# Transfers of a non-local block through scratch memory, and a new order of work in a chain of attention units

### Which function is being tuned?

```python
def _block(x, H, W, shift, mask, ...):
    h = layernorm(x, n1g, n1b)            # then a roll by -shift, and windows of 64 tokens
    q, k, v = (qkv[0] * SCALE, qkv[1], qkv[2])
    attn = jnp.einsum('bhnd,bhmd->bhnm', q, k) + bias[None]      # + mask in the second block
    attn = jax.nn.softmax(attn, axis=-1)
    o = jnp.einsum('bhnm,bhmd->bhnd', attn, v) @ pw + pb         # then back to the image
    x = shortcut + o
    h2 = layernorm(x, n2g, n2b)
    return x + (jax.nn.gelu(h2 @ f1w + f1b, approximate=False) @ f2w + f2b)
```

```python
f = jnp.einsum('bnc,bcm->bnm', theta, xf)            # 1024 x 1024 scores of 32 channels
y = jnp.einsum('bnm,bmo->bno', jax.nn.softmax(f, axis=-1), g_x)
W_y = jnp.einsum('oi,bihw->bohw', Wz, y) + bz[None, :, None, None]
return W_y + x
```

### What does the change do?

In the last stage, half of the operand transfers (images 1 and 3) go through scratch memory in DRAM (`split_rows`): the sync queue writes four copies of high or low parts and then loads all 96 rows of an operand in one transfer. Images 0 and 2 are still copied directly, left operands from GpSimd's queue and right ones from the sync queue. The added tokens go through `token_rows` and are loaded with one transfer for each part instead of four; a part's store is one or two transfers instead of four. Shift rows stand earlier in the queue.

In the attention chain: on TensorE `project(u - 2)` stands elsewhere in turns 0 and 3, and in turn 2 `denominators` and `values` come ahead of the wait for the MLP's residual; the spread of a unit whose keys VectorE shares is signalled in two parts (`a_kb`); ScalarE makes the masked queries of an early unit (`max_queries`) before its exponentials, and the GELU before `sums_copy`; the split of the second block's bias (`bias_high`, `bias_low`) is done in unit 2 instead of 6; `residual` calls on VectorE and `normalise` calls on GpSimd stand elsewhere.

```diff
@@ -271,6 +271,7 @@
         n_left = sem("n_left")
+        n_kept, n_tokens = [[sem(f"{n}{h}") for h in range(HALVES)] for n in ("n_kept", "n_tokens")]
         n_xq = [sem(f"n_xq{u}") for u in range(HALVES * IMGS)]
@@ -626,8 +627,9 @@
                     pe.wait_ge(s_bk0[b], 32)
+                if at == (1 if keys_by_vector(u) else 2):
+                    pe.wait_ge(a_kb, 2 * u + 2)
                 if at == 2:
-                    pe.wait_ge(a_kb, 2 * u + 2)
                     if keys_by_vector(u):
@@ -727,30 +729,36 @@
                     exp_scores(u, third=lambda: contract(pe, blk, pair))
-                    pe.wait_ge(s_mres[pair], blk + 1)
                 elif early:
...
+                if k == 2:
+                    denominators(u - 1)
+                    values(u + 1)
+                    pe.wait_ge(s_mres[pair], blk + 1)
                 max_scores(u + 1, 0)
+                if k == 0:
+                    pe.wait_ge(a_qx, u + 2)
+                    project(u - 2)
                 max_scores(u + 1, 1)
...
                     denominators(u - 1)
-                    pe.wait_ge(a_qx, u + 2)
-                    project(u - 2)
                     values(u + 1)
...
                     max_scores(u + 1, 2)
+                    pe.wait_ge(a_qx, u + 2)
+                    project(u - 2)
                     sums(u)
...
                     max_scores(u + 1, 3)
-                else:
+                elif k != 2:
                     values(u + 1)
-                    if u + 2 < TOTAL and k != 2:
+                    if u + 2 < TOTAL:
                         queries_keys(u + 2, True)
@@ -770,7 +778,7 @@
                     expand(pe, blk, pair)
-                elif u >= 2:
+                elif u >= 2 and not early:
                     if k == 2 and more:
@@ -859,11 +867,10 @@
                     keys(u + 1)
+                    max_queries(u + 1)
                 for i in range(IMGS):
...
                         logs_pairs(act, n, pair)
-                    if i == 2 and next_early:
-                        max_queries(u + 1)
                     exps(u, i)
@@ -871,12 +878,12 @@
                     sums_logs(u - 1)
-                    if k == 0:
+                    if k == 0 or next_early:
                         invert_sums(u - 1)
...
                     keys(u + 2)
-                if u > 0 and k != 0:
+                if u > 0 and k != 0 and not next_early:
                     invert_sums(u - 1)
@@ -886,14 +893,15 @@
                     squares(act, 3, pair)
-                sums_copy(u)
                 if k == 1:
...
                         gelu(act, blk, pair, f)
+                sums_copy(u)
+                if k == 1:
                     table(EXP_AND_LN)
...
                     deviations(act, 3, pair)
-                if u == UNITS0 - 2:
+                if u == 2:
                     bias_high(act, 1)
@@ -967,7 +975,7 @@
                     residual(dve, u - 2)
-                elif k != 2 and u >= 3:
+                elif k is None and u >= 3 or k == 0 and u == PAIR or k == 3:
                     residual(dve, u - 3)
@@ -981,10 +989,12 @@
                     maxima(u + 1, at)
+                    if k == 3 and blk == 0 and at == 2:
+                        residual(dve, u - 2)
                 max_spread(u + 1)
...
                     ahead(1)
-                if u == UNITS0 - 2:
+                if u == 2:
                     bias_low(dve, 1)
@@ -1011,12 +1021,12 @@
                 after(pool, a_ots, done["out"])
-                for a in range(1 if shared else 2):
-                    r = slice(64 * a, 64 * a + 64)
+                for a, w, count in ((0, 0, 1), (0, 1, 1)) if shared else ((0, 0, 2), (1, 0, 2)):
+                    r, ws = slice(64 * a, 64 * a + 64), slice(w, w + count)
                     nc.gpsimd.tensor_tensor(
-                        pairs(kbx, b, a)[r], k32[r, b].unsqueeze(2).broadcast_to([64, 2, NH, WTOK]),
-                        head8[r].unsqueeze(1).unsqueeze(3).broadcast_to([64, 2, NH, WTOK]), ALU.mult)\
-                        .then_inc(a_kb, 2 if shared else 1)
+                        pairs(kbx, b, a)[r, ws], k32[r, b, ws].unsqueeze(2).broadcast_to([64, count, NH, WTOK]),
+                        head8[r].unsqueeze(1).unsqueeze(3).broadcast_to([64, count, NH, WTOK]), ALU.mult)\
+                        .then_inc(a_kb, 1)
                 done["spread"] += 2
@@ -1036,10 +1046,11 @@
                 if k == 3 and UNITS0 - 1 <= u < TOTAL - 1:
+                    normalise(u - 2)
                     stage(u + 1)
+                    spread(u + 1)
                     stage(u + 2)
-                    normalise(u - 2)
-                    spread(u + 1)
+                    normalise(u - 1)
                     stage(u + 3)
@@ -1048,7 +1059,7 @@
                 else:
-                    if u >= 2:
+                    if u >= 2 and done["out"] < u - 1:
                         normalise(u - 2)
@@ -1271,9 +1282,10 @@
                 if s == 0:
-                    pe.wait_ge(n_ops[i], OPERANDS if i != 2 else OPERANDS // 2)
-                    if i == 2:
-                        pe.wait_ge(n_left, OPERANDS // 2)
+                    pe.wait_ge(n_zero, 2 * IMGS)
+                    pe.wait_ge(n_ops[i], 16 * 2 if i % 2 else DIRECT // 2)
+                    if i % 2 == 0:
+                        pe.wait_ge(n_left, DIRECT // 2 * (i // 2 + 1))
                 if m < 2:
@@ -1374,7 +1386,7 @@
-            return 16 * QUAD * (u // 2)
+            return 16 * (1, 2)[u % 2] * (u // 2)
@@ -1409,7 +1421,7 @@
                 dve.wait_ge(n_tmp, u + 1)
-                dve.wait_ge(n_xq[u], 16 * QUAD)
+                dve.wait_ge(n_xq[u], 16)
                 dve.wait_ge(n_out[u % 2], stored(u))
@@ -1479,29 +1491,56 @@
                 pool.wait_ge(n_tmp, u + 1)
-                pool.wait_ge(n_xq[u], 16 * QUAD)
+                pool.wait_ge(n_xq[u], 16)
                 after(pool, n_out[u % 2], stored(u))
...
-        OPERANDS = 12 * 16
+        DIRECT = 12 * 16
+        SLOTS = 4
         ROWS = P // SIDE
-
-        def operand_rows(queue, i, tiles, loaded):
+        split_rows = nc.dram_tensor("split_rows", [HALVES, SLOTS, 2, C, TOK], F32, kind="Internal").ap()
+        token_rows = nc.dram_tensor("token_rows", [HALVES, 2, C, TOK], F32, kind="Internal").ap()
+        LEFT = (lop, ((0, hi4), (2, hi4)), ((1, lo4),))
+        RIGHT_SIDE = (rop, ((0, hi4), (1, hi4)), ((2, lo4),))
+
+        def direct_rows(queue, i, side, loaded):
             h, j = divmod(i, 2)
-            for dst, parts in tiles:
-                for n, part in enumerate(parts):
+            dst, high, low = side
+            for arrived, parts in ((n_hi, high), (n_lo, low)):
+                queue.wait_ge(arrived, h + 1)
+                for n, part in parts:
                     for s in range(2):
...
-        LEFT, RIGHT_SIDE = ((lop, (hi4, lo4, hi4)),), ((rop, (hi4, hi4, lo4)),)
-
         def nl_sync(sp):
+            def by_image(rows):
+
+                return rows.rearrange("j c (s t) -> s (j c) t", s=2)
+
+            def keep_high(h):
+                sp.wait_ge(n_hi, h + 1)
+                for slot in (0, 1, 3):
+                    sp.dma_start(by_image(split_rows[h, slot]), half_cols(hi4, h).bitcast(F32)).then_inc(n_kept[h], 16)
+
+            def keep_low(h):
+                sp.wait_ge(n_lo, h + 1)
+                sp.dma_start(by_image(split_rows[h, 2]), half_cols(lo4, h).bitcast(F32)).then_inc(n_kept[h], 16)
+
+            def keep_tokens(h):
+                sp.dma_start(by_image(token_rows[h]), half_cols(xb, h)).then_inc(n_tokens[h], 16)
+
+            def operands(i):
+                h, j = divmod(i, 2)
+                sp.wait_ge(n_kept[h], 16 * SLOTS)
+                for dst, first in ((lop, 1), (rop, 0)):
+                    sp.dma_start(dst[0:3 * C, i].bitcast(F32), split_rows[h, first:first + 3, j]).then_inc(n_ops[i], 16)
+
             def shift_row(u):
@@ -1511,28 +1550,35 @@
                 (h, j), s = divmod(u // 2, 2), u % 2
-                r = slice(64 * s + C * j, 64 * s + C * j + C)
-                for q in range(QUAD):
-                    sp.dma_start(xq[C * q:C * q + C, u, :], half_cols(xb, h)[r, q * P:(q + 1) * P]).then_inc(n_xq[u], 16)
+                sp.wait_ge(n_tokens[h], 16)
+                sp.dma_start(xq[:, u, :], token_rows[h, j, :, s * HALF:(s + 1) * HALF].rearrange("c (q t) -> q c t", q=QUAD))\
+                    .then_inc(n_xq[u], 16)
...
                 sp.wait_ge(n_res, u + 1)
-                for q in range(QUAD):
-                    y = (u % 2 * HALF // SIDE + ROWS * q + SHIFT) % SIDE
-                    sp.dma_start(out[u // 2, :, y:y + ROWS, :], res[C * q:C * q + C, u % 2]).then_inc(n_out[u % 2], 16)
-
-            sp.wait_ge(n_lo, 1)
-            sp.wait_ge(n_zero, 2 * IMGS)
-            for i in range(2):
-                operand_rows(sp, i, LEFT + RIGHT_SIDE, n_ops[i])
```

(35 more changed lines are left out.)

### What did one profiled run look like?

One profiled execution on the slowest core, in us unless ns is written; L12 is line 12 of the kernel. 1 busy time (PEld: TensorE's weight loads), 2 busy tenths in 40 slices (PEclk: granted clock), 3 DMA queues, 4 the chain that ended last, 5 costly groups with the idle time before them and its releaser, 6 DMA issues.

```text
span 283.6 us, 8148 instructions; the slowest of 8 cores (276.0 to 283.6 us)
## 1 busy us (share of the span) xinstructions
PE 223.8 (79%) x3234; PEld 123.6 (44%) x3234; DVE 157.1 (55%) x300; ACT 170.1 (60%) x417; POOL 110.3 (39%) x148
## 2 busy tenths in 40 slices
PE   1878999979886679889679884679899892199981
PEld 1346566654443535535445441444335461146430
DVE  2138788754844666635665752372666782068222
ACT  1365789857975575975766990322657681067780
POOL 5123678774672375396375462020024110011111
PEclk9975899999999799999999999595599998569997
DMA  7428000000033011000011003420004131100000
GB/s 162 122 55 209 1 5 3 2 2 2 3 76 76 2 37 39 5 2 2 2 38 42 3 0 86 103 55 21 2 0 99 31 96 28 28 14 7 10 14 19
DMA packets 8709, 10.68 MB, mean 38 GB/s; under 512 B 2336, under 2 KB 4544, under 8 KB 8672
## 3 DMA queue, kind: packets, MB, share of 16 engines
q1 hardware_dynamic: 8000, 8.98, 13.1%
q10 hardware_dynamic: 480, 0.79, 1.4%
q0 software_dynamic: 192, 0.39, 0.6%
HBM read 2.80 MB, written 0.52 MB: 12 GB/s over the span
## 4 chain that ended last, share of the span: by engine, by line
PE 58%; SPq 11%; ACT 11%; DVE 7%; issue 6%; DMA 4%; POOL 1%; ACTq 0%; DVEq 0%; POOLq 0%
PE ps L1267 9%; SPq L1499 6%; PE ps L664 5%; PE ps L634 5%; PE ps L1320 5%; PE ps L646 4%; PE ps L678 4%; SPq L1516 3%; PE ps L440 3%; PE ps L657 3%; DMA xa<-x_dram 2%; PE ps L684 2%; DVE m L1384 2%; PE ps L606 2%; PE ps L616 2%
## 5 line engine op out<-in xcount | busy, mean ns | idle before, releaser
L1016 POOL TENSOR_TENSOR kbx<-k,cst 64x1024 fp32r<-64x1024 f32 x29 | 57.1, 1968 | 44.9 <-ACT k L792 25.8
L1384 DVE TENSOR_REDUCE m<-ps 128x1 f32<-128x512 f32 x64 | 41.5, 679 | 43.6 <-PE ps L1267 43.6
L1267 PE MATMUL ps<-rop,lop 127*128 127x512 f32 (+1 forms) x128 | 45.9, 478 | 21.0 <-DMA rop<-cr 11.4
L943 DVE TENSOR_REDUCE mneg<-ps 128x8 f32<-128x512 f32 x64 | 41.9, 686 | 29.6 <-PE ps L634 29.4
L1466 ACT ACTIVATE ex<-ps 128x512 f32<-128x512 f32 x64 | 34.9, 601 | 20.5 <-PE ps L1267 20.4
L807 ACT ACTIVATE ex<-ps 128x512 f32<-128x512 f32 x64 | 33.9, 599 | 21.3 <-PE ps L664 21.2
L1267 PEld LDWEIGHTS ps<-rop,lop 127*128 127x128 f32 (+1 forms) x128 | 25.2, 216 | 38.8 <-DMA rop<-cr 11.9
L634 PE MATMUL ps<-kbx,qm 128*128 128x512 f32 x64 | 25.7, 474 | 7.2 <-ACT qm L801 3.8
L1480 POOL TENSOR_TENSOR tmp<-nd,rcp 128x128 f32<-128x128 f32 x7 | 3.2, 459 | 53.6 <-DVE rcp L1400 53.6
L935 DVE SCALAR_TENSOR_TENSOR qx<-ps,folds,cst 128x512 f32<-128x512 f32 x32 | 22.4, 742 | 0.1
L664 PE MATMUL ps<-bst,keyhot 128*128 128x512 f32 x64 | 21.6, 443 | 0.0
(11 more groups left out here) (138 smaller groups left out, 335.3 us busy)
## 6 DMA issues: line engine op xcount, KB each, us to landing
kbx<-byr SPq DMA_DIRECT2D x4, 256.0 KB, 3.6
kbx<-bmq SPq DMA_DIRECT2D x4, 256.0 KB, 3.2
kbx<-bmq SPq DMA_DIRECT2D x8, 128.0 KB, 2.5
rop<-hi SPq DMA_DIRECT2D x16, 64.0 KB, 2.0
lop<-hi SPq DMA_DIRECT2D x12, 64.0 KB, 2.0
xa<-x_dram ACTq DMA_DIRECT2D x4, 128.0 KB, 6.7
byk<-biases_dram SPq DMA_DIRECT2D x4, 128.0 KB, 6.1
rop<-lo SPq DMA_DIRECT2D x8, 64.0 KB, 2.0
```

Source lines behind the costliest of these rows:

```text
L943: nc.vector.tensor_reduce(mneg[:, u % 2, NH * t:NH * t + NH], ps[:, 2 + at % 2, :].rearrange("p (h m) -> p h m", h=NH), AX_X, ALU.max, neg ...
L1016: nc.gpsimd.tensor_tensor(pairs(kbx, b, a)[r], k32[r, b].unsqueeze(2).broadcast_to([64, 2, NH, WTOK]), head8[r].unsqueeze(1).unsqueeze(3). ...
L1267: return nc.tensor.matmul(out, lhs[:, i, nb * P:(nb + 1) * P], rhs[:, i, h * HALF:(h + 1) * HALF], start=True, stop=True)
L1384: nc.vector.tensor_reduce(m16[:, i % 2, nb, half:half + 1], max_bank(m), AX_X, ALU.max).then_inc(n_red, 1)
```

### How long did it take before?

| | |
|---|---|
| time, median of 3 runs | 283.5 us (283.28 to 285.01) |
| the profiled execution | 285.35 us, span of its slowest core 283.6 us (others 276.0 to 279.5) |
| TensorE busy | 223.8 us, 79% of the span |
| ScalarE, VectorE, GpSimd busy | 60%, 55%, 39% |
| chain that ended last, by engine | PE 58%, sync queue 11%, ScalarE 11%, VectorE 7%, issue 6%, DMA 4% |
| sync queue's lines in the chain | L1499 (operand rows) 6%, L1516 (residual tokens) 3% |

### What happened to the run time?

The edit cost 8.2% of the run time.

| | median us | fewest to most | ratio to the kernel before, 95% interval |
|---|---|---|---|
| before | 284.25 | 283.28 to 286.26 | |
| changed | 307.87 | 307.0 to 308.85 | 1.082 [1.075, 1.090] |

A forecast was written before the change was run, and what follows sets the result against it. The prediction took TensorE in the last stage to be held by the sync engine's transfer queue, not arithmetic. Gains of 20 us there and 2 us in the attention units gave 283.5 - 22 = 261.5 us, predicted as 262, range 256 to 269 us.

The forecast's parts named there:

- The sync engine's queue holds TensorE in the last stage: Last stage: 12 operand transfers and 16 residual copies, 17 us, precede image 2's shift row; TensorE waits 11.4 us.
- The new queue needs 11 issues or 7 us ahead of that row: Last stage, before image 2's shift row: 5 scratch writes, 2 operand loads, 4 copies; the 11.4 us wait should vanish.
- It ends slower if a half's write and the load behind it take over 15 us: Last stage: loads of images 1 and 3 stall scores twice by some 10 us, giving 287 us; chance of slower 0.02.
- The last stage gains 20 us (11.4 + 4 + 1.6 + 1.2 + 2): Last stage: image 2's shift row, first scores' wait, another operand wait, last store and clock; 20 us, all on the chain.
- the first three terms: Last stage waits: 11.4 us for image 2's shift row, 4 of 6.4 us before first scores, another 1.6 us.
- The 1.2 us for the last part's store: End of last stage: the last part's store needs 2 issues instead of 4, saving 1.2 us.
- The 2 us for the clock: TensorE after the long last-stage wait: a shorter pause keeps the clock and gives back perhaps 2 us.
- The reordered units gain 2 us: Attention units, 143 us: reordering fills waits but pushes other work back, for a gain of 2 us.
- The reason given, shorter waits for masked queries: Attention units: reordering can fill TensorE's two waits for masked queries, 3.8 us, and some shorter ones.
- The chance of 0.95 for faster: Whole kernel: chance 0.95 that the change makes it faster by over 1%.

### Why was the prediction wrong?

The forecast was 262 us, faster by 22 us; the kernel took 307.9 us, slower by 24 us. The main cause is the shape of the transfers through scratch memory. Each of the writes has 2 entries in its outermost dimension and each operand load 3, and they ran on about 2 and 3 of the core's 16 DMA engines: 53 and 68 GB/s. With the same bytes through DRAM in the same order, but 128 rows outermost in the writes and 32 in the loads, the engines moved 274 GB/s while it wrote (some direct copies among them), and the kernel took 259.5 us. So 48.4 us are the price of the narrow transfers in this order of the queue. The writes carry most of it: with only the writes wide the kernel took 267.3 us, with only the loads wide 291.5 us. With each narrow write cut into two of 64 rows, at the old addresses, it took 267.7 us, so the layout in DRAM isn't the cause.

The Trainium skill has the rule for this, in "DMA: Bandwidth & Descriptors", section "Why a DMA increments its semaphore by 16 and not by 1": a copy is given the largest number of engines up to 16 that divides the slowest dimension of both its sides. For 2 and 128 entries that is 2, for 3 and 96 it is 3. The trace agrees, with 2.2 and 2.9 engines busy, and with 128 rows on both sides it shows 14 busy where the rule gives 16.

Point by point:

- The sync engine's queue holds TensorE in the last stage, with 28 issues of 0.62 us, 17 us, ahead of the shift row of image 2: right in kind. There were 32: the store of the first part, 4 issues and 1.97 us, stood ahead of that row too, and from the first issue to the row passed 20.4 us. The kernel before waited 11.4 us there, and with the new last stage and wide transfers that wait is gone.
- The new queue needs 11 issues or 7 us ahead of that row (5 writes, 2 loads, 4 copies of tokens): this step failed. In the changed kernel they took 37.7 us, from 225.5 to 263.2 us, with one shift row of 5.0 us among them. The step counted a transfer through scratch memory at the price of its issue, and gave its bytes no time at all. In the first half, the four operand writes took 23.4 us from the first issue to the first load behind them, and the shift row behind the loads landed 19.5 us later. Even with wide writes and loads the same stretch took 12.8 us, with 4 more issues. The shapes of the access patterns stood in the diff (`s (j c) t` with s = 2), and I didn't read them; I counted only issues.
- It ends slower if a half's write and the load behind it take over 15 us; the loads of images 1 and 3 then stall the scores twice by some 10 us, and it is 287 us: the mechanism was named, at less than half of its size, and given a chance of only 0.02. From the first write to the first scores of image 1 passed 38.0 us, and those scores waited 17.9 us. The second stall was another one: the scores of image 3 waited only 2.5 us, but the last shift row of image 1, behind the writes of the second half, held TensorE for 18.2 us. So the slow transfers held up shift rows and not only operand rows. The waits for such rows grew from 19.4 to 48.2 us.
- The last stage gains 20 us (11.4 + 4 + 1.6 + 1.2 + 2): with wide transfers about this comes. The reordered chain with the old last stage took 278.9 us, and with the new last stage and wide transfers 259.5 us: 19.3 us. The waits for rows fell from 18.2 to 2.2 us between these two, 16.0 us, where the first three terms make 17.0. The 1.2 us for the last part's store didn't come: from the last tokens added to the end of the span pass 3.3 us in the kernel before, in the changed one and in the one with wide transfers alike. The 2 us for the clock weren't measured alone; 3.3 us of the 19.3 lie outside the waits for rows. That the total came out near is in part luck.
- The reordered units gain 2 us: too small. With the reordering alone the kernel was 5.1 us faster, and the last stage's first high part started 4.5 us earlier in the changed kernel. The reason given, shorter waits for masked queries, carries little of it, as waits for the maxima grew at the same place; the idle time ahead of the projection fell from 3.3 to 0.4 us.
- The chance of 0.95 for faster leaned on a large idle time in the trace. That time was really there; but what was to be put in its place had no row in the trace (nothing was written to scratch memory before), and its price was assumed.

### What carries over to other kernels?

A transfer has three prices: its issue (0.6 us here when nothing stood in its way, 5 to 8 us behind narrow transfers), its bytes over the DMA engines that it runs on, and its landing (2.0 us for a direct copy of 64 KB). When a diff merges many small transfers into few large ones, write down the size of the outermost dimension of both sides before counting the issues saved: 1.05 MB took 20 us with 2 entries there and about 6 with 128. Two issues of 64 rows beat one issue of 2 x 64 rows by far: 267.7 against 307.9 us for this kernel. In a profile, a low and flat busy share of the DMA engines (0.14 of 16) during a long wait for a DMA is the sign of it. And a total that comes out near its forecast doesn't confirm each term: ask of each what it measured.

### What did the runs show of the hardware?

A narrow transfer also blocks the queue behind it. The issue of the write of the low part, which took 1.02 us in the kernel with wide transfers, took 4.79 us in the changed kernel, and the issue of a shift row of 2 KB took 8.39 us for 0.73 us. Its landing suffered too, as it stood behind the loads: 17.0 us from the start of its issue. So the 0.6 us that an issue took in the kernel before is not a constant; it held while the transfers ahead drained quickly.

The clock of TensorE behaved as in the kernel before. After the waits of 4.3, 18.2 and 3.6 us five matmuls took 2.50 us each time, the same as after the 11.4 us wait before the change, and the granted clock was 0.50 (1.2 GHz) in the changed kernel's stretch from 194 to 206 us, in which TensorE stood still.
